# The second fc product moved from the fc1 loop into the next sample's attention, with nine blocks of g kept

**Profile.** The page is one execution under the profiler, slowest core; times in us unless marked ns, Lnnn a source line. Parts: engine busy times, 40 slices in busy tenths (PEclk is TensorE's granted clock), DMA queues, the critical chain, the costliest instruction groups (busy, mean ns, idle before and its releaser), DMA issues.

```text
span 667.2 us, 14298 instructions
## 1 busy us (share of the span) xinstructions
PE 589.5 (88%) x4680; PEld 447.8 (67%) x4680; DVE 455.4 (68%) x1489; ACT 278.9 (42%) x582; POOL 122.4 (18%) x192
## 2 busy tenths in 40 slices
PE   5976979889989999799979997999799989976997
PEld 4525656678668866686778665877686668755754
DVE  2635863688778855887688648876887489665253
ACT  2412125344734463437434634464436434633221
POOL 0000010132112210321132103310322023203200
PEclk9988555989898958898979688989797789996999
DMA  8943300230122011302230113011401040230002
GB/s 245 310 130 99 85 3 1 71 91 2 56 81 78 2 53 54 105 0 55 64 95 0 55 32 108 20 55 44 114 1 55 9 115 21 57 125 1 0 37 106
DMA packets 34318, 43.95 MB, mean 66 GB/s; under 512 B 5010, under 2 KB 27298, under 8 KB 33906
## 3 DMA queue, kind: packets, MB, share of 16 engines
q1 hardware_dynamic: 34130, 43.51, 22.6%
q10 hardware_dynamic: 160, 0.08, 0.0%
HBM read 19.88 MB, written 4.52 MB: 37 GB/s over the span
## 4 chain that ended last, share of the span: by engine, by line
PE 34%; issue 30%; DVE 21%; POOL 5%; DMA 5%; ACT 2%; DVEq 1%; SPq 1%; POOLq 0%; ACTq 0%
PE bank L329 32%; DVE PT L1094 2%; DMA gates<-in_b_gate 2%; DVE rowmax L1220 2%; POOL small L938 2%; POOL rstd L932 1%; PE bank L473 1%; POOL g_lo L953 1%; DMA wskew<-in_w_skew 1%; DVE products L1075 1%; DVE xb L1250 1%; DVE gated L1248 1%; DVE small L1092 1%; DVE small L1087 1%; DVE PT L1096 1%
## 5 line engine op out<-in xcount | busy, mean ns | idle before, releaser
L1220 DVE TENSOR_REDUCE rowmax<-bank 128x2 f32<-128x512 f32 x128 | 84.6, 686 | 8.4 <-PE bank L329 6.6
L938 POOL TENSOR_TENSOR small<-small,power 64x1 f32<-64x1 f32 x64 | 35.3, 551 | 295.6 <-ACT products L813 295.6
L953 POOL TENSOR_TENSOR g_lo<-g,g_hi 128x256 fp32r<-128x256 f32 x72 | 54.5, 759 | 139.8 <-ACT g_hi L861 139.4
L329 PE MATMUL bank<-h_hi,wfc_hi 128*128 128x256 f32 x216 | 65.2, 307 | 5.5 <-DVE h_hi L1202 5.4
L825 ACT ACTIVATE probs<-bank 128x1024 f32<-128x1024 f32 x64 | 63.2, 1019 | 15.4 <-PE bank L329 14.6
L858 ACT ACTIVATE g<-bank,bfc 128x256 f32<-128x256 f32 x72 | 34.2, 474 | 82.0 <-PE bank L329 80.8
L329 PEld LDWEIGHTS bank<-q_st,k_st 74*128 74x128 f32 x256 | 43.1, 237 | 35.1 <-ACT probs L825 17.2
L329 PE MATMUL bank<-q_st,k_st 74*128 74x256 f32 x256 | 56.5, 360 | 9.1 <-ACT probs L825 6.7
L329 PE MATMUL bank<-k_st,q_st 72*128 72x256 f32 x256 | 58.0, 319 | 5.0 <-DMA k_st<-qk_lo 3.4
L811 ACT ACTIVATE u_j<-bank 64x288 f32<-64x288 f32 x64 | 25.8, 404 | 84.1 <-PE bank L329 84.1
L329 PE MATMUL bank<-PT,e_j 96*64 96x288 f32 x128 | 51.0, 484 | 6.1 <-DVE PT L1096 4.5
(11 more groups left out here) (192 smaller groups left out, 1304.5 us busy)
## 6 DMA issues: line engine op xcount, KB each, us to landing
wskew<-in_w_skew SPq DMA_DIRECT2D x10, 288.0 KB, 4.0
q_st<-qk_hi SPq DMA_DIRECT2D x32, 90.0 KB
q_st<-qk_lo SPq DMA_DIRECT2D x32, 90.0 KB
k_st<-qk_hi SPq DMA_DIRECT2D x32, 90.0 KB
k_st<-qk_lo SPq DMA_DIRECT2D x32, 90.0 KB
xa<-in_x SPq DMA_DIRECT2D x8, 288.0 KB, 2.9
xb<-in_x SPq DMA_DIRECT2D x8, 288.0 KB, 3.0
gate_bc<-gate_scratch SPq DMA_DIRECT2D x8, 288.0 KB, 3.6
```

The costliest lines, as they stand in the source:

```text
L329: return pe.matmul(out, lhsT, rhs, start=start, stop=stop)
L938: pool.tensor_tensor(small[:, 0:1], small[:, 1:2], power[0:R, 1:2], ALU.pow).then_inc(S["root_out"], 1)
L953: pool.tensor_tensor(g_lo[:, j % NG, :], g32[:, j % NG, :], g_hi[:, j % NG, :].bitcast(f32), ALU.subtract).then_inc(S["glo_out"], 1)
L1220: dve.tensor_reduce(rowmax[:, :, h], bank[:, 4 + h % 2, :].rearrange("p (t m) -> p t m", t=NT), AX.X, ALU.max).then_inc(S["max_out"], 1)
```

**Timings so far.**

| | before |
|---|---|
| time, median of 3 runs | 659.83 us (658.54 to 668.5) |
| profiled execution: its own time, span | 669.0 us, 667.2 us |
| TensorE busy (4680 matmuls) | 589.5 us, 88% |
| VectorE busy | 455.4 us, 68% |
| ScalarE busy | 278.9 us, 42% |
| GpSimd busy | 122.4 us, 18% |
| row maxima on VectorE (128 times) | 84.6 us, 686 ns each |
| chain that ended last: TensorE, issue, VectorE | 34%, 30%, 21% |

**Task.**

```python
ada = silu(cond) @ w_ada + b_ada                  # shift, scale, gate, twice
x = x + gate_a * attn(modulate(ln(x), shift_a, scale_a))
h = modulate(ln(x), shift_f, scale_f)
h = gelu(h @ w_fc1 + b_fc1) @ w_fc2 + b_fc2       # 288 -> 1152 -> 288
x = x + gate_f * h
U = qr(P).Q;  R = expm(skew(silu(cond) @ W.T + b))
z = x @ U;  y = x + (z @ R - z) @ U.T
```

**Change tried.** All nine blocks of the high and low parts of g are kept. fc2 leaves the loop over the fc1 blocks; two blocks of it come ahead of the next sample's scores and the other seven between its scores and weighted sums. With it move the residual that uses it (`x3`), the transposes and first modulated input of the sample after (`t1`, `h1`, `h1_low`), which use the same banks, and reflector steps 5 and 6. gelu now waits for the low part of block j - 3 instead of its product.

```diff
--- before.py
+++ after.py
@@ -125,7 +125,7 @@
 
         NG = 3
         g32 = sb("g32", [P128, NG, N])
-        g_hi, g_lo = sb("g_hi", [P128, NG, N], f32r), sb("g_lo", [P128, NG, N], f32r)
+        g_hi, g_lo = sb("g_hi", [P128, FT, N], f32r), sb("g_lo", [P128, FT, N], f32r)
 
 
         xa = sb("xa", [P128, NT, D])
@@ -523,6 +523,8 @@
             def scores(n, i):
 
                 if i == 0:
+
+                    at_least(pe, S["gelu_out"], n * FT)
                     pe.wait_ge(S["nm_in"], (n + 1) * 32)
                     pe.wait_ge(S["ones_in"], 16)
                 if i >= 2:
@@ -596,41 +598,47 @@
             def fc2(n, k):
                 pe.wait_ge(S["glo_out"], n * FT + k + 1)
                 for tt in range(NT):
-                    last = mm3(bank[:, tt, 0:D], (g_hi[:, k % NG, tt * P128:(tt + 1) * P128],
-                                                  g_lo[:, k % NG, tt * P128:(tt + 1) * P128]),
+                    last = mm3(bank[:, tt, 0:D], (g_hi[:, k, tt * P128:(tt + 1) * P128],
+                                                  g_lo[:, k, tt * P128:(tt + 1) * P128]),
                                (wfc2_hi[:, k, :], wfc2_lo[:, k, :]), k == 0, k == FT - 1)
                 last.then_inc(S["fc2k_pe"], 1)
 
-            def attention(n, last_attention):
-
+            def attention(n, last_attention, second=lambda k: None):
+
+                second(0)
+                second(1)
                 pe.wait_ge(S["nm_out"], n + 1)
                 qr(n, 4, 7)
-                for i in range(4):
+                for i in range(3):
                     scores(n, i)
+                    second(i + 2)
+                scores(n, 3)
+                qr(n, 5, 7)
+                second(5)
                 pv(n, 0)
                 scores(n, 4)
-                if not last_attention:
-                    t1(n + 1)
-                qr(n, 5, 7)
+                second(6)
+                sums(n, 0)
                 scores(n, 5)
-                sums(n, 0)
+                second(7)
                 pv(n, 1)
                 scores(n, 6)
                 spread(n, 0)
+                second(8)
+                sums(n, 1)
                 scores(n, 7)
-                sums(n, 1)
-                if last_attention:
-
-                    pe.wait_ge(S["x3_out"], n * NT)
-                else:
-
-                    pe.wait_ge(S["h32_1"], (n + 2) * KB)
-                qr(n, 6, 1)
+                spread(n, 1)
                 pv(n, 2)
-                spread(n, 1)
+                at_least(pe, S["gated2"], n * NT)
+                if not last_attention:
+                    t1(n + 1)
                 sums(n, 2)
                 pv(n, 3)
                 spread(n, 2)
+                if not last_attention:
+
+                    pe.wait_ge(S["h32_1"], (n + 2) * KB)
+                qr(n, 6, 1)
                 sums(n, 3)
 
 
@@ -668,11 +676,7 @@
                     if j == 2:
 
                         pe.wait_ge(S["v_out"], (n + 1) * NT)
-                    for h in MAX_HEADS[j][:1]:
-                        max_scores(n, h)
-                    if j >= 2:
-                        fc2(i, j - 2)
-                    for h in MAX_HEADS[j][1:2]:
+                    for h in MAX_HEADS[j][:2]:
                         max_scores(n, h)
                     if j in (1, 3, 5):
                         qr(n, 1 + j // 2, 7)
@@ -680,9 +684,7 @@
                         square(i * PER_SAMPLE_SQ + (j // 2 - 1))
                     for h in MAX_HEADS[j][2:]:
                         max_scores(n, h)
-                fc2(i, FT - 2)
-                fc2(i, FT - 1)
-                attention(n, last_attention)
+                attention(n, last_attention, lambda k: fc2(i, k))
 
 
             pe.wait_ge(S["silu"], 1)
@@ -834,31 +836,32 @@
 
             def attention(n, last_attention):
                 pivot_row(n, 4, 7)
-                for i in range(4):
+                for i in range(3):
                     exp(n, i)
+                pivot_row(n, 5, 7)
+                exp(n, 3)
                 o_copy(n, 0)
                 exp(n, 4)
-                pivot_row(n, 5, 7)
                 exp(n, 5)
-                if not last_attention:
-                    h1(n + 1)
                 o_copy(n, 1)
                 exp(n, 6)
                 exp(n, 7)
+                o_copy(n, 2)
+                if not last_attention:
+                    h1(n + 1)
+                o_copy(n, 3)
                 pivot_row(n, 6, 1)
-                o_copy(n, 2)
-                o_copy(n, 3)
 
             def gelu(n, following):
                 for j in range(FT):
                     act.wait_ge(S["fc1_pe"], n * FT + j + 1)
                     if j >= NG:
 
-                        act.wait_ge(S["fc2k_pe"], n * FT + j - 2)
+                        act.wait_ge(S["glo_out"], n * FT + j - 2)
                     act.activation(g32[:, j % NG, :], bank[:, 2 + j % 2, 0:N], ACT.Gelu_apprx_tanh,
                                    bias=bfc1[:, j:j + 1]).then_inc(S["gelu_out"], 1)
                     act.wait_ge(S["gelu_out"], n * FT + j + 1)
-                    act.activation(g_hi[:, j % NG, :], g32[:, j % NG, :], ACT.Copy).then_inc(S["ghi_out"], 1)
+                    act.activation(g_hi[:, j, :], g32[:, j % NG, :], ACT.Copy).then_inc(S["ghi_out"], 1)
                     if following is not None and j in (1, 3, 5):
                         pivot_row(following, 1 + j // 2, 7)
 
@@ -950,7 +953,7 @@
 
             def g_low(n, j):
                 pool.wait_ge(S["ghi_out"], n * FT + j + 1)
-                pool.tensor_tensor(g_lo[:, j % NG, :], g32[:, j % NG, :], g_hi[:, j % NG, :].bitcast(f32),
+                pool.tensor_tensor(g_lo[:, j, :], g32[:, j % NG, :], g_hi[:, j, :].bitcast(f32),
                                    ALU.subtract).then_inc(S["glo_out"], 1)
 
             def attention(n, last_attention):
@@ -1264,28 +1267,29 @@
                     dve.wait_ge(S["gated2"], n * NT + tt + 1)
                     dve.tensor_tensor(xb[:, tt, :], xb[:, tt, :], gated[:, tt, :], ALU.add).then_inc(S["x3_out"], 1)
 
-            def attention(n, last_attention):
+            def attention(n, last_attention, finish=lambda: None):
                 if not last_attention:
                     norm_stats(n + 1, 0, xa, S["stat1"], S["mv1"])
                 qr_first(n, 4)
                 if not last_attention:
                     norm_apply(n + 1, 0, xa, S["rstd1"], S["xn1"])
                 qr_second(n, 4)
+                qr_first(n, 5)
+                qr_second(n, 5)
+                inverse(n, 0)
+                normalize(n, 0)
+                inverse(n, 1)
+                normalize(n, 1)
+                finish()
                 if not last_attention:
                     h1(n + 1)
-                qr_first(n, 5)
-                inverse(n, 0)
-                qr_second(n, 5)
-                normalize(n, 0)
+                inverse(n, 2)
+                normalize(n, 2)
                 if not last_attention:
                     h1_low(n + 1)
-                inverse(n, 1)
-                normalize(n, 1)
                 qr_first(n, 6)
-                inverse(n, 2)
+                inverse(n, 3)
                 qr_second(n, 6)
-                normalize(n, 2)
-                inverse(n, 3)
 
             def step(i, last_attention):
                 n = i + 1
@@ -1315,8 +1319,7 @@
                         square(i * PER_SAMPLE_SQ + h // 5)
                 neg_max(n)
                 square(i * PER_SAMPLE_SQ + 2)
-                x3(i)
-                attention(n, last_attention)
+                attention(n, last_attention, lambda: x3(i))
 
             dve.memset(ones_r[:].bitcast(f32), 1.0).then_inc(S["ones_set"], 1)
             norm_stats(0, 0, xa, S["stat1"], S["mv1"])
```

**Forecast.** TensorE and its order were taken to set the time in both stretches. Per step, 2.3 us gained, 3.5 us and 1 us lost: net +2.2 us, seven steps, about +15 us, giving 674 us, range 653 to 690.

**After the run.** The kernel now needs 5.6% more time.

The changed kernel takes 700.87 us (median of ten runs, 696.53 to 704.53), the kernel before 668.15 us in its ten runs (658.54 to 681.79). The ratio is 1.056, with a 95% interval of 1.050 to 1.062: slower by more than 2%. The ratio compares fast executions alone, a slow one being over 1.5% longer than the fastest of its kernel, and the profiled one of the kernel before (669.0 us) was slow, so that its rows may show more low clock than a fast one would. The profiled executions have spans of 667.2 us and 702.9 us, and the mean granted clock rises from 0.877 to 0.903.

What follows compares the result with a forecast made beforehand.

Steps and rivals of the forecast that it cites:

- The fc1 stretch gets 2.3 us shorter: First stretch, some 24 us: seven fc2 blocks (5.5 us) leave; VectorE has about 3 us idle to give up, 2.3 us gained.
- The attention grows by 3.5 us: Attention: 5.5 us of fc2 enter, 2 us taken as filling TensorE idle time and low clock, so 3.5 us longer.
- The late reflector step costs 1 us: Moved reflector step, issued just ahead of the next step's first projection, holds TensorE up; with later transposes and low parts, 1 us.
- Seven like steps: Whole kernel: the net +2.2 us a step counted for seven steps, about +15 us.
- The way in which the time was to end on the other side: Attention: fc2 fills waits that count as busy, growing only 1 us; first stretch gives 3.5 us; -2.5 us a step, about 642 us.

**Why the prediction was right in its direction and wrong in its size.**

The main cause: fc2 was moved out of a stretch that does not get shorter by it, into one that pays nearly its full time and has to run in a later order. At full clock the fc1 stretch took 24.42 us with its fc2 blocks and 24.28 us without. With 4.8 us of fc2 computed there again as filling it took 24.45 us; with 4.8 us of fc2 added to the attention, the attention took 26.26 us in place of 21.92 us. And with fc2 (and reflector step 5) back in the old places, an attention at the same full clock took 17.98 us, 3.9 us less than the changed one.

The later order is what the moved blocks bring with them: the residual waits for the last fc2 block, the next sample's transposes for the residual's banks, and reflector step 6 for the transposes. Its share is not small. With that order kept and fc2 and step 5 back, the kernel was still 4.3% slower than before (2.8% to 5.8%), most of the 5.6%. But that figure holds low clock too, as three of its six attentions took 22.8 to 24.7 us at 0.59 to 0.70, and its last one 24.37 us at 0.78, where the last one before took 17.50 us at 1.00. So both parts are shown, and how the loss divides between them is not: fc2 in the attention costs matmul time and holds the clock up. In the changed kernel's last attention, where the clock hides little, both stand together: from its first scores to the output projection it took 17.50 us before and takes 24.20 us after (clock 1.00 and 0.96), 6.7 us more.

Point by point:

- *The fc1 stretch gets 2.3 us shorter.* This is the step that failed. The prediction took VectorE's idle time there (1.75 us in 14, about 3 us in the stretch) as time to be given up once TensorE had less to do. At full clock the stretch went from 24.42 to 24.28 us, 0.14 us. Of VectorE's 3.26 us without work only 0.6 us had been a wait for TensorE, the rest were short gaps between its own instructions: VectorE, with the row maxima and the reflector steps, already set the pace, and fc2 took up time in which TensorE waits without it (4.0 us of the emptied stretch for the row maxima). Halving the maxima instead (4.2 us less by their durations) shortened the stretch to 22.08 us; what limits it then was not taken apart. That TensorE was busy for 23.45 of 24.42 us misled: with 19.25 us busy the stretch is as long. With 0.14 us in place of 2.3 us the prediction's own sum would have been 4.4 us a step, some 690 us. The Trainium skill says this of the measure, in "Perfetto Trace Analysis", section "Identifying the Most-Contended Engine": the busy share of matmuls is no good measure of how close the engine is to its limit. This trace agrees: 23.45 us busy and 19.25 us busy go with the same length.
- *The clock was left out of that term.* The emptied stretch lost clock in four steps of six (0.75 to 0.87, 25.2 to 27.4 us), so that its mean grew by 1.21 us where 2.3 us of gain were forecast. That the missing matmuls had a part in it is shown: with seven fc2 blocks a step computed again between the fc1 blocks as filling, the clock stayed at 0.98 to 1.00, and six stretches took 146.9 us in place of 154.2 us. They are not all of it, since the first two emptied stretches kept 1.00. The Trainium skill, "TensorE: Matmul & The Clock Gate", Part 1, has the throttled state as the default, which activity releases. The filled stretches at 0.98 to 1.00 agree with that; it does not explain that in one emptied stretch TensorE was under way for 9.0 of 9.0 us (367 to 376 us) at 0.50.
- *The attention grows by 3.5 us.* The price of the 5.5 us of matmuls at full clock was 3.9 us, so the term was sized well for what it counted. Its mean grew by only 1.72 us, because the profiled kernel before was worse than the one step that was read: every second attention took 23.3 us at a clock of 0.63, and with fc2 in it the attention stays at 1.00 in all six steps. The prediction read a step whose attention took 17.3 us and took it for all; the 24.20 us that it read also held 5 us of the next step's projections.
- *The late reflector step costs 1 us.* The mechanism was right, and the stretch up to the output projection grew by 1.25 us a step: TensorE waits 1.34 us ahead of that projection, for a normalization that VectorE does behind the late step. Putting fc2 and step 5 back left this 1.25 us as it was.
- *Seven like steps.* The seventh is not like the others: it has no clock to win back in its attention, and with the end it cost 10.64 us, not 2.2 us: 6.7 us in the last attention, 0.9 us ahead of its fc1 stretch and 3.1 us behind the last output projection, at a mean clock of 0.88 there in place of 0.93.

Together, forecast and result in us: six steps at 2.2 and 4.18, the rest at 2.2 and 10.64. That 4.18 us comes near the 4.4 us of the sum without the gain is luck: the fc1 stretch grew by 1.21 us where it should have shrunk by 0.14 us, and the attention by 1.72 us in place of 3.5 us, both by the clock. And 674 us was counted from 659.83 us, the median of three executions, where ten gave 668.15 us; some 8 of the 27 us between 674 and 700.87 us are this.

The way in which the time was to end on the other side, fc2 filling waits in the attention, is partly there (in the late order without fc2, at full clock, TensorE is busy for 14.96 of 17.98 us, and 5.5 us of fc2 lengthen that by 3.9 us) but is outweighed.

What stays open: why the granted clock falls in one step and not in the next with the same instructions, how the loss divides between fc2 and the late order, and which part of the late order costs most.

**What to carry to other kernels.**

Before moving work out of a stretch to relieve an engine, find out what a microsecond of that work costs there: add it once more, and see whether the stretch gets longer. Ask of another engine's idle time what it waits for; 3.26 us of it held only 0.6 us that the relieved engine could give back. TensorE busy for 96% of a stretch was not what paced it; the same blocks were nearly free there and cost 0.7 to 0.9 us a microsecond where they went. Read the granted clock of several steps, not of one, before a stretch's length is put into a sum, and when work moves between stretches, follow the transposes, residuals and buffers that must move with it.

**What the runs showed of the hardware that was not expected.**

Less work made the kernel slower: with 4.8 us of matmuls left out of each of seven attentions it took 709.97 us in place of 700.87 us. The granted clock in the six attentions of the loop fell from 1.00 to between 0.71 and 0.84, and together they took 142.6 us in place of 132.0 us. With fc2 back between the fc1 blocks and reflector step 5 left in its new place, the clock fell early in a wait of 2.33 us and stayed for about 17 us (316.2 to 333.2 us) at 0.50, the lower of the two levels (1.2 of 2.4 GHz), in which 16 matmuls of the weighted sums took 1.94 us in place of 1.07 us. And 42 matmuls without use in each step raised the mean clock of a whole execution from 0.903 to 0.929 at no clear change in time (701.25 us).
